# First stage of a sandwich block in groups of four row tiles, with the features on partitions

## The edit

Four row tiles form a group. VectorE writes the normed rows itself, in one `tensor_scalar`. ScalarE alone copies the turned rows out of PSUM, in pieces of 1024 columns, into a slab that holds a group. The projection has the weights stationary and 512 rows moving, in two passes of 128 features (the rotated order of the rope keys is a fourth set of 64 weight columns), so that the latents come out with features on partitions and no second turn is made. Sums of squares over the features are one float32 product with a block matrix of ones. The rotation of the keys is done for each group. The values of the last group are formed within head 0 of the attention and copied out by VectorE, and the queries of head 0 are formed before the last group is projected. x has six buffers, where it had three; the normed rows have three. The order of the loads at the start is another one, and the scaling of the query weight stands behind the fifth tile.

```diff
-    wqkva_d = din("wqkva", [D, 192])
+    wqkva_d = din("wqkva", [D, 256])
...
         @blk.sync
             for rt in range(RT_F):
-                if rt >= 3:
-                    sp.wait_ge(a_ln, rt - 2)
+                if rt >= NXT:                      # NXT = 6, GR = 4
+                    sp.wait_ge(x_ln, rt - NXT + 1)
...
         @blk.gpsimd
+            pl.dma_start(out=ident_b[:, :], in_=ident_d[:, :]).then_inc(d_ident, 16)
+            pl.dma_start(out=wqkva_b[:, :].rearrange("p (t c) -> p t c", c=256), ...)
...
-            for rt in range(RT_F):
-                pl.memset(Vsb[rt][:, :], 1.0).then_inc(p_V1, 1)
+                pl.memset(Vsb[rt][:, :].rearrange("p (h c) -> p h c", c=65)[:, :, 64:65],
+                          1.0).then_inc(p_V1, 1)
...
         @blk.tensor
+            def project(g):
...
+                te.wait_ge(a_slab, 2 * GR * (g + 1))
...
+                for ps, c, done in ((psA, 0, t_PA), (psB, 128, t_PB)):
+                    for t in range(RT_F):
+                        mm = te.matmul(ps[:, :], wqkva_b[:, t * 256 + c:t * 256 + c + 128],
+                                       slab[g % 2][:, t * 512:(t + 1) * 512], start=(t == 0),
+                                       stop=(t == RT_F - 1), skip_group_check=True)
+                    mm.then_inc(done, 1)
+            def squares(g):
...
+                te.matmul(psX[k % 2][:, :], blk_f[:, :], sq[:, :], start=True,
+                          stop=True).then_inc(t_X, 1)
...
+            merge_qk()
...
+            for c in range(2):
+                te.matmul(psP[c][:, 0:512], wqbaug_b[:, 0:128], rqT[:, c * 512:(c + 1) * 512], ...)
+                te.matmul(psP[c][:, 512:1024], wqbaug_b[:, 128:256], ...)
+            project(RT_F // GR - 1)
+            squares(RT_F // GR - 1)
...
+                if h == 0 and kt in (0, 2, 3, 5):
+                    values(RT_F - GR + (0, 2, 3, 5).index(kt))
+                if h == 0 and kt == 11:
+                    te.wait_ge(v_VL, 2 * GR)
                 if h + 1 < NH:
-                    if kt == 0:
+                    if kt == (0 if h else 8):
                         query_a(h + 1, 0)
...
         @blk.scalar
-                ac.activation(lnb[i2][:, :], xtmp[rt % 3][:, :], AF.Identity,
-                              bias=nbias[i2][:, 0:1], scale=rstd[i2][:, 0:1]).then_inc(a_ln, 1)
...
+                for half in range(2):
...
+                    ac.activation(
+                        slab[rt // GR % 2][:, :].rearrange("p (t r) -> p t r", r=512)[
+                            :, half * 8:(half + 1) * 8, rt % GR * 128:(rt % GR + 1) * 128],
+                        psP[half][:, :].rearrange("p (t r) -> p t r", r=128),
+                        AF.Identity).then_inc(a_slab, 1)
...
         @blk.vector
-            ve.tensor_scalar(wq3[:, :, 64:192], wq3[:, :, 64:192], qnw_b[:, 0:1], None,
-                             ALU.mult).then_inc(v_wq, 1)
...
+            def norm(rt):
...
+                ve.tensor_scalar(lnb[rt % 3][:, :], xtmp[rt % NXT][:, :], mv[i2][:, 0:1],
+                                 rstd[i2][:, 0:1], ALU.subtract, op1=ALU.mult).then_inc(x_ln, 1)
+            def rope_keys(g):
...
+                ve.tensor_tensor(u_s[:, :], psA[64:128, :], cosk_b[:, cols], ALU.mult)
+                n = vs.after(ve.tensor_tensor(t_s[:, :], psB[64:128, :], sink_b[:, cols], ALU.mult))
+                ve.wait_ge(vs.sem, n)
+                ve.tensor_tensor(cT[64:128, cols], u_s[:, :], t_s[:, :], ALU.add).then_inc(v_kp, 1)
+            def latents(g):
...
+                if g < RT_O // GR:
+                    ve.tensor_tensor(rqT[0:64, cols], psB[0:64, :], rs[64:128, :], ALU.mult)
+                ve.scalar_tensor_tensor(cT[0:64, cols], psA[0:64, :], kvnw_b[:, 0:1], rs[0:64, :],
+                                        ALU.mult, ALU.mult).then_inc(v_ct, 1)
```

More of the change, by code:

```diff
@@ L26 @@
 EPS_RMS = 1e-6
-ACT_PRJ = [9 * (rt + 1) if rt < RT_O else 9 * RT_O + 5 * (rt - RT_O + 1) for rt in range(RT_F)]
+GR = 4
+NXT = 6
+X_USES = []
+for _rt in range(RT_F):
+    if _rt >= GR and _rt % GR == 2:
+        X_USES.append(("R", _rt // GR - 1))
+    if _rt >= GR and _rt % GR == 3:
+        X_USES += [("V", GR * (_rt // GR - 1) + i, half) for i in (0, 1) for half in (0, 1)]
+    if _rt >= 2 * GR and _rt % GR == 0:
+        X_USES += [("V", GR * (_rt // GR - 2) + i, half) for i in (2, 3) for half in (0, 1)]
+X_USES += [("V", RT_F - 2 * GR + i, half) for i in (2, 3) for half in (0, 1)]
+X_USES.append(("R", RT_F // GR - 1))
+N_XA = len(X_USES)
+X_USES += [("V", RT_F - GR + i, half) for i in range(GR) for half in (0, 1)]
+X_AT = {use: k for k, use in enumerate(X_USES)}
 def _yarn_cos_sin(seq_len=SEQ, dim=64):
@@ L172, in build_full @@
         bcat_b = wmem.take("bcat_b", [128, D])
-        one = Stretch(nc, c0, SB_HI)
+        one = Stretch(nc, d0, SB_HI)
+        wkvbv_b = one.take("wkvbv_b", [64, NH * 64])
+        sq = one.take("sq", [128, 512], F32)
+        rs = one.take("rs", [128, 512], F32)
+        blk_f = one.take("blk_f", [128, 128], F32)
         wqnt_b = one.take("wqnt_b", [64, NH * 64])
         wknt_b = one.take("wknt_b", [64, NH * 64])
[L178 to L184, removed]
+        wqkva_b = one.take("wqkva_b", [128, RT_F * 256])
         st6 = [one.take(f"st6{i}", [128, 24], F32) for i in range(2)]
         mv = [one.take(f"mv{i}", [128, 2], F32) for i in range(2)]
[L187 to L190, removed]
+        rstd = [one.take(f"rstd{i}", [128, 1], F32) for i in range(2)]
+        xtmp = [one.take(f"xtmp{i}", [128, D], F32) for i in range(NXT)]
+        lnb = [one.take(f"lnb{i}", [128, D]) for i in range(3)]
+        slab = [one.take(f"slab{i}", [128, RT_F * 512]) for i in range(2)]
         two = Stretch(nc, a0, b0)
@@ L224, in build_full @@
         PS1 = contextlib.ExitStack()
[L225 to L228, removed]
+        psP = [PS1.enter_context(nc.psum_tensor(f"psP{i}", [128, 1024], F32)) for i in range(2)]
+        psA = PS1.enter_context(nc.psum_tensor("psA", [128, 512], F32))
+        psB = PS1.enter_context(nc.psum_tensor("psB", [128, 512], F32))
+        psX = [PS1.enter_context(nc.psum_tensor(f"psX{i}", [128, 512], F32)) for i in range(2)]
         PS1.close()
@@ L241, in build_full @@
         d_rows, d_wqkva = sem("d_rows"), sem("d_wqkva")
-        d_x = [sem(f"d_x{i}") for i in range(3)]
+        d_x = [sem(f"d_x{i}") for i in range(NXT)]
         d_wo, d_agw, d_bcat = sem("d_wo"), sem("d_agw"), sem("d_bcat")
@@ L247, in build_full @@
         d_last = sem("d_last")
[L249 to L253, removed]
+        p_eps, p_V1, p_blk = sem("p_eps"), sem("p_V1"), sem("p_blk")
+        v_wq, v_stat, x_ln = sem("v_wq"), sem("v_stat"), sem("x_ln")
+        a_lnrs, a_rstd, a_sq, a_lns, a_rs = sem("a_lnrs"), sem("a_rstd"), sem("a_sq"), sem("a_lns"), sem("a_rs")
+        t_T, a_slab = sem("t_T"), sem("a_slab")
+        t_PA, t_PB, t_X, x_X = sem("t_PA"), sem("t_PB"), sem("t_X"), sem("x_X")
+        v_kp, v_ct, v_VL = sem("v_kp"), sem("v_ct"), sem("v_VL")
         p_row = sem("p_row")
@@ L314, in _pool @@
             pl.dma_start(out=wknt_b[:, :], in_=wknt_d[:, :]).then_inc(d_wqk, 16)
-            pl.dma_start(out=wkvbv_b[:, :], in_=wkvbv_d[:, :]).then_inc(d_wkvbv, 16)
-            pl.memset(eps_b[:, :], EPS_LN).then_inc(p_eps, 1)
-            pl.memset(eps_r[:, :], EPS_RMS).then_inc(p_eps, 1)
+            pl.memset(blk_f[:, :], 0.0).then_inc(p_blk, 1)
+            pl.wait_ge(p_blk, 1)
+            pl.memset(blk_f[0:64, 0:64], 1.0).then_inc(p_blk, 1)
+            pl.wait_ge(p_blk, 2)
+            pl.memset(blk_f[64:128, 64:128], 1.0).then_inc(p_blk, 1)
+            pl.wait_ge(p_blk, 3)
             pl.memset(ones_f[:, :], 1.0).then_inc(p_one, 1)
@@ L326, in _pool @@
             pl.wait_ge(p_one, 4)
-            pl.dma_start(out=ident_b[:, :], in_=ident_d[:, :]).then_inc(d_ident, 16)
+            for rt in range(RT_F):
+                pl.memset(Vsb[rt][:, :].rearrange("p (h c) -> p h c", c=65)[:, :, 64:65],
+                          1.0).then_inc(p_V1, 1)
             pl.memset(ones_b[:, :], 1.0).then_inc(p_row, 1)
@@ L351, in transposes @@
             def transposes(rt):
[L352 to L364, removed]
+                te.wait_ge(x_ln, rt + 1)
@@ L365, in transposes @@
+                for half in range(2):
+                    if rt >= 1:
+                        te.wait_ge(a_slab, 2 * (rt - 1) + half + 1)
+                    for t in range(8):
+                        tt = half * 8 + t
+                        mm = te.matmul(psP[half][:, t * 128:(t + 1) * 128],
+                                       lnb[rt % 3][:, tt * 128:(tt + 1) * 128], ident_b[:, :],
                                        start=True, stop=True)
                     mm.then_inc(t_T, 1)
[L368 to L379, removed]
-                                       stop=(t == RT_F - 1), skip_group_check=True)
-                mm.then_inc(t_C, 1)
@@ L383, in flip @@
[L383 to L392, removed]
```

(197 more changed lines are left out.)

114 lines of the change are left out of this document (34 added, 80 removed).

## The program it belongs to

```python
h = layernorm(x)                                   # rows of 2048
q   = rms_norm(h @ wq_a, q_w) @ wq_b               # rank 64 -> 16 heads x (64 nope + 64 rope)
ckv = h @ wkv_a                                    # 64 latent + 64 rope key
kv  = rms_norm(ckv[..., :64], kv_w) @ wkv_b        # 16 heads x (64 nope key + 64 value)
q_pe, k_pe = rope(q_pe), rope(ckv[..., 64:])
attn = softmax(q k^T * 128**-0.5) v                # 16 heads, 2048 keys
x = x + layernorm(attn @ wo)
f = layernorm(x)
x = x + layernorm(f @ W.T + b + top-2 gated LoRA of 8 experts)
```

## The kernel as it stood

| what | value |
|---|---|
| time, median of 3 runs | 666.87 us (665.58 to 667.29) |
| profiled execution, its own time | 667.01 us |
| its span (core 1, the slowest) | 665.5 us |
| busy over the span | TensorE 543.2 us, VectorE 391.1 us, ScalarE 394.9 us |
| 40 to 60 us | TensorE 10.96 us busy at a granted clock of 1.00 |
| 60 to 80 us | TensorE 12.80 us busy at 0.67, ScalarE 14.54 us, VectorE 11.43 us, 136 GB/s |
| 80 to 100 us | TensorE 12.50 us busy at 0.67, ScalarE 15.74 us, VectorE 11.09 us, 105 GB/s |
| 150 to 165 us | TensorE 12.36 us busy at 0.50 |
| 200 to 220 us (attention) | TensorE 20.00 us busy at 1.00, ScalarE 19.57 us |
| a load of one row tile of x (1 MB), issue to landing | 6.1 us median, 18.0 us at most |

### One profiled run, no edit

How to read it: one execution, slowest core, us unless ns; L and a number is a source line. 1 busy time by engine, 2 the same in 40 slices (tenths; PEclk the granted TensorE clock), 3 DMA queues, 4 the chain that set the end, 5 groups by cost and what they waited for, 6 DMA issues and landing times.

```text
span 665.5 us, 9076 instructions; the slowest of 8 cores (659.4 to 665.5 us)
## 1 busy us (share of the span) xinstructions
PE 543.2 (82%) x3024; PEld 273.8 (41%) x3024; DVE 391.1 (59%) x707; ACT 394.9 (59%) x604; POOL 37.6 (6%) x56
## 2 busy tenths in 40 slices
PE   0055666658299999999999999996899999999974
PEld 0044444445034444444444444443344444444432
DVE  0575555662736666666666666358275675675633
ACT  0067777775299999999999999912123223223211
POOL 8700000000510000000000000000000000000000
PEclk9998666775599999999999999997899999999978
DMA  8844343310399998000000000260030330110111
GB/s 178 132 126 134 121 127 128 128 63 2 52 152 169 170 168 116 0 1 1 1 0 1 1 0 24 104 191 0 1 124 4 128 121 6 64 64 1 64 64 64
DMA packets 14622, 49.81 MB, mean 75 GB/s; under 512 B 6576, under 2 KB 6576, under 8 KB 10608
## 3 DMA queue, kind: packets, MB, share of 16 engines
q0 software_dynamic: 9232, 15.67, 15.9%
q1 hardware_dynamic: 5344, 33.56, 14.7%
HBM read 56.50 MB, written 8.39 MB: 98 GB/s over the span
## 4 chain that ended last, share of the span: by engine, by line
PE 71%; DVE 9%; ACT 9%; issue 6%; DMA 3%; DVEq 0%; ACTq 0%; POOL 0%; POOLq 0%
PE psS L484 17%; PE psF L575 17%; PE psO L497 16%; PE psW L542 7%; DMA wqbaug_b<-wqbaug 3%; PE psC L378 3%; PE psP L363 2%; ACT lnb L650 2%; DVE st L801 2%; PE psPr L440 1%; PE psPr L453 1%; DVE slab L821 1%; PE psPr L474 1%; PE psF L588 1%; PE psF L585 1%
## 5 line engine op out<-in xcount | busy, mean ns | idle before, releaser
L710 ACT ACTIVATE eS<-psS 128x1024 bf16<-128x1024 f32 x256 | 244.5, 1028 | 19.2 <-PE psS L484 17.0
L484 PE MATMUL psS<-QX,cT 128*128 128x512 bf16 x512 | 153.8, 383 | 1.7 <-DVE QX L877 1.7
L497 PE MATMUL psO<-eS,V 128*65 128x512 bf16 x512 | 152.1, 379 | 0.6 <-ACT eS L710 0.6
L575 PE MATMUL psF<-Wt,lnT 128*128 128x512 bf16 x512 | 120.1, 391 | 3.9 <-DVE xr L1027 3.8
L363 PE MATMUL psP<-ident_b,lnb 128*128 128x128 bf16 x256 | 28.4, 272 | 82.1 <-ACT lnb L650 43.6
L497 PEld LDWEIGHTS psO<-eS,V 128*65 128x65 bf16 x512 | 56.9, 111 | 59.8 <-DVE O_s L885 3.9
L575 PEld LDWEIGHTS psF<-Wt,lnT 128*128 128x128 bf16 x512 | 50.6, 100 | 65.5 <-issue 11.2
L484 PEld LDWEIGHTS psS<-QX,cT 128*128 128x128 bf16 x512 | 41.6, 98 | 50.4 <-ACT eS L710 29.1
L363 PEld LDWEIGHTS psP<-ident_b,lnb 128*128 128x128 bf16 x256 | 20.5, 120 | 94.7 <-issue 94.6
L1010 DVE BATCH_NORM_STATS2 st6f<-psF 128x6 f32<-128x512 f32 x32 | 21.5, 693 | 58.0 <-PE psF L588 58.0
L542 PE MATMUL psW<-wo_b,woL 128*128 128x512 bf16 x224 | 50.0, 379 | 3.4 <-ACT a_sb L744 3.4
(11 more groups left out here) (119 smaller groups left out, 558.2 us busy)
## 6 DMA issues: line engine op xcount, KB each, us to landing
xtmp<-x_full SPq DMA_DIRECT2D x16, 1024.0 KB, 6.1
Wt<-wt POOLq DMA_DIRECT2D x16, 512.0 KB, 53.9
xr<-x_full SPq DMA_DIRECT2D x8, 1024.0 KB, 6.7
out<-xr SPq DMA_DIRECT2D x7, 1024.0 KB, 4.1
wo_b<-wo POOLq DMA_DIRECT2D x1, 4096.0 KB, 31.6
out<-xr SPq DMA_DIRECT2D x4, 256.0 KB, 2.5
wqkva_b<-wqkva POOLq DMA_DIRECT2D x1, 768.0 KB, 16.1
agw_b<-agw POOLq DMA_DIRECT2D x1, 544.0 KB, 77.1
```

The lines of the kernel that those rows point to most:

```text
L484: mm = te.matmul(psS[g % 2][:, c * 512:(c + 1) * 512], cT[:, kt * 128:(kt + 1) * 128], QX[h % 2][:, c * 512:(c + 1) * 512], start=True, st ...
L497: mm = te.matmul(psO[i % 3][0:65, :], Vsb[kt][:, h * 65:(h + 1) * 65], eS[g % NE][:, c * 512:(c + 1) * 512], start=(kt == 0), stop=(kt == ...
L575: te.matmul(psF[:, c * 512:(c + 1) * 512], lnT2[q % 2][:, t * 128:(t + 1) * 128], Wt_sb[t][:, c * 512:(c + 1) * 512], start=(t == 0), stop ...
L710: ac.activation(eS[g % NE][:, :], psS[g % 2][:, :], AF.Exp, scale=SCALE).then_inc(a_exp, 1)._wait_ge(t_S, g + 1)
```

## Timing with the edit

Run time went down by 1.5%.

The kernel after takes 656.23 us (655.42 to 657.65) where the kernel before took 666.38 us in the same comparison: a ratio of 0.985, with an interval of 0.9827 to 0.9872. It is faster by 1.5%, or 10 us; forecast were 622 us, 45 us less. The profiled execution has a span of 653.9 us on its slowest core (core 0), against 665.5 us.

A forecast was written before the change was run, and what follows sets the result against it. The prediction took the first stage to be bound by a chain across engines, not by one engine, with attention unchanged. It summed 666.9 - 30 (tile pace) - 12 (start) - 5 (tail) + 2 (deferred values) = 622 us, range 607 to 643.

The forecast's parts named there:

- I take 5.8 us a tile, which saves 15 x 2.0 = 30 us: First stage: a row tile takes 5.8 us in place of 7.8, VectorE's work being 5.1 to 5.3; saves 30 us.
- strongest way to the other side: Half-clock group projection blocks turning 14 us per group, loads contend: tile 8.5 us, tail 35, end 671 us; chance of slower 0.04.
- 12 us saved: Start: weight scaling no longer stands before the statistics; first tile ready near 17 us, limited by loads; 12 us saved.
- 6.1 us of a load of x: Loads in the first stage: a load of x was taken to land in 6.1 us.
- Half clock: TensorE in the first stage: eight products a tile take 3.7 us at half clock, 7.1 with values and squares; about half at full clock.
- The tail: From the last norm's end to first scores: 28.8 us before, about 24 after, so 5 us saved.
- The cost of the deferred values: Head 0 of the attention: forming the deferred values there costs about 2 us.

## Looking back

### Why the prediction was wrong

The direction was right; 622 us with a range of 607 to 643 was far too low, and 34 us are to be explained. The forecast puts the norm of tile 5 at 52 us and that of tile 15 at 110; they started at 61.8 and 144.1. So 10 us arise up to tile 5, where the loads still weigh, and 24 between the two.

**The step that failed: "I take 5.8 us a tile, which saves 15 x 2.0 = 30 us".** It was made from the busy time of each engine per tile, VectorE 5.1 to 5.3 us the largest at full clock, and these are near: a group of four tiles keeps VectorE busy 19.1 us (4.8 a tile) and TensorE 21.5 us (5.4 a tile). But 5.8 us a tile supposes that the engines work side by side. They take turns, as the forecast itself had said of the kernel before. This is the chain of waits of the kernel after, from one key rotation to the next (start, duration, engine, tile written and line; u_s is the rotation, st the statistics, lnb the norm, psP the turning, psX L415 the squares, rs the inverse norms, psX L425 and V the values, psA and psB the two passes of the projection):

```profile
97.27 0.69 DVE u_s L862
...
99.39 2.48 DVE st L837 x4
...
102.29 1.35 DVE lnb L852
103.64 0.24 issue
103.88 1.87 PE psP L382 x16
105.75 1.83 PE psX L415 x2
...
107.71 0.70 ACT rs L714
...
108.49 0.64 ACT rs L717
...
110.66 1.27 DVE lnb L852
111.93 0.24 issue
112.17 1.87 PE psP L382 x16
114.04 0.98 PE psX L425 x2
...
115.16 0.62 ACT V L723
...
115.91 1.07 PE psX L425 x2
116.98 1.82 PE psP L382 x16
118.81 0.98 PE psX L425 x2
...
119.93 0.62 ACT V L723
...
120.68 1.07 PE psX L425 x2
...
122.08 5.73 PE psA L397 x15
127.81 3.47 PE psB L397 x16
...
131.44 0.69 DVE u_s L862
```

It goes through VectorE, TensorE, ScalarE, VectorE and TensorE in every group, and before the projection twice from TensorE to ScalarE and back, for the values of two tiles: 2.9 us each time. VectorE executes in the order written. Its rotation of a group's keys stands behind the second norm of the next group, and it waits there for both passes of the projection; the statistics and norms that TensorE will ask for next stand behind it. So VectorE is idle for 11.2 us, and afterwards TensorE is idle, 5.9 and 4.6 us in this group, until VectorE has caught up.

**The main cause of the measured outcome** is this place of the rotation in VectorE's order: with the rotation alone put two row tiles later the kernel took 640.4 us in place of 656.2, and a group 27.9 us in place of 34.2. That is 15.8 of the 34 us. With 15 of the 16 products of the projection's second pass left out, and so without the features of that pass, a group took 30.7 us and the kernel 646.8 us, which shows from the other side that the projection lies in series with VectorE's work. The forecast's strongest way to the other side had the same pace, 8.5 us a tile, but another cause: a projection at half clock that blocks the turning for 14 us a group. The measured pace is 8.2 to 8.5 us a tile, but both passes together took 9.2 us, and most of TensorE's idle time came behind them, through VectorE's order; that the pace was hit is in part luck. The kernel is still faster than the one before, because 9.3 us of the early start are left at tile 5 and the tail gives 5 us; the ten tiles between give nothing (82.3 us, against 80.8 before).

**"12 us saved" by the start.** The first norm starts at 18.9 us where it started at 35.0, 16 us earlier. But that lead wasn't carried on. The forecast took over the 6.1 us of a load of x from the kernel before, where three were in flight; with six the median was 13.0 us. And it didn't ask what five tiles at 4.5 us a tile need besides x: the first projection started at 53.6 us, and the norm of tile 5 at 61.8 us where the forecast implies 52. In the kernel after the weights landed late, beside more loads of x in flight. Late weights alone are not the cause, though: with all the weights of the stage loaded ahead of the fourth or the sixth tile of x, the first projection started at 53.4 and 53.2 us, and the kernel took 655.0 and 654.1 us; now x came late instead. With three buffers for x in place of six the projection started at 50.3 us and the kernel took 651.8 us. In the first 60 us the loads of x and of the weights used 92% of the DMA engines. So this stretch is bound by loads, but not shown to be so in any order: how much of it an order that puts only the 1 MB of projection weights ahead would give back was not tried. The Trainium skill, page "DMA: Bandwidth & Descriptors", section "Queues, rings and completion order", says that each DMA engine goes round the queues that have work for it, packet by packet; the traces agree in so far as the weights' landing time fell from 50.8 to 25 us when fewer loads of x stood beside them.

**TensorE's clock.** Half clock was in the sum for part of the stage, and rightly: from 97.3 to 131.4 us the granted clock averaged 0.65, and in a window of a first pass (87.5 to 93 us) it was 0.53, near the lower level of 1.2 GHz, after a stretch (73 to 87.5 us) in which TensorE was busy for 8.2 of 14.5 us at 0.50; in one of a second pass (93 to 97 us) it was 1.00, the level of 2.4 GHz. The first pass took 5.7 us, the second 3.6, which makes 2.1 us a group. The turning of a tile took 1.87 us at the lower level, three times in a group, and 1.06 at the upper; the squares took 2.02 us, and 1.02 in the last group at the upper. Together that is about 5.5 us a group, an estimate from these rows, and it lies on the chain. But TensorE's busy time, half clock included, was 5.4 us a tile, below the 5.8 of the forecast: the clock lengthens the turns, and is not the step that failed. No run separates it from the waits; with the rotation later it rose to 0.76 over a group.

**The tail** was sized right as a sum: from the start of the last norm to the first scores it took 30.9 us before and takes 25.9 us now, 5 us less, as forecast. In part this is luck. The sum left out the values of two tiles, for which TensorE and ScalarE take turns from 147.4 to 153.2 us, and the projection took 8.7 us, near the low end of its 7 to 14. The cost of the deferred values was forecast at 2 us; first scores come 12.8 us earlier and the span ends 11.6 us earlier, which leaves 1.2 us for it.

**What stays open.** With both the rotation later and the weights earlier the kernel took 635.8 us, 14 us above the forecast. A group is still 27.5 us there and not 23.2; in the run with the rotation alone moved, VectorE still waited 4.2 to 6.5 us for the projection and 4.1 us for the inverse norms, and the values of two tiles still stood in the chain ahead of the projection, 2.9 us each. Which order of the engines' work would remove these was not tried. So of the 24 us after the loads the place of the rotation is shown for 15.8, and the rest is open.

### What to carry to other kernels

A sum of busy times per tile is a floor: here 5.4 us of the busiest engine, against 8.2 to 8.5 measured. Before it is taken for a pace, walk once through each engine's program order across a group and ask, at each wait, which work of the same engine stands behind it and who needs that. In larger groups such a wait should grow, since it lasts for the whole of another engine's long pass; no run here varied the group. An operation that consumes a long pass belongs behind all the work that can be done during it. A start that comes earlier is worth only what the next load-bound point lets through: sum the bytes that the first dependent product needs, x and weights together, before counting the gain.

### What the runs showed that was not expected

The scaling of the query weight (64x2048, bfloat16) took 6.58 us in the kernel before and 0.745 us in the kernel after, the same instruction on the same shape:

```profile
14.77 14.59 POOL L336 MEMSET V<- 128x1040 bf16 x16
23.32 6.58 DVE L794 TENSOR_SCALAR wqbaug_b<-wqbaug_b,qnw_b 64x2048 bf16<-64x2048 bf16 x1 [23.32 <-DMA wqbaug_b<-wqbaug]
```

These are two lines of the timeline of before. The instruction ended at 29.90 us, just after the 16 memsets of GpSimd, at 29.36. In the kernel after it runs at 58.3 us, with GpSimd idle. The Trainium skill, page "SBUF — State Buffer", section "SBUF: two separate sides", says that VectorE in a 2-port mode and GpSimd hold a shared port in turn, each for a whole instruction. The trace agrees in that the VectorE instruction was held up until GpSimd was done. But each memset took 0.99 us, so it was held for some six of them and not for one, and no run here isolates the cause.

Fetching further ahead can slow a kernel down: with six buffers for x in place of three, and nothing else changed, it took 656.2 us in place of 651.8.
